# Step 1, odd tiles: the exponential and two evaluations of a later tile issued ahead of the copies of the kept columns

**Profiler page.** The page is one execution under the profiler, slowest core; times in us unless marked ns, Lnnn a source line. Parts: engine busy times, 40 slices in busy tenths (PEclk is TensorE's granted clock), DMA queues, the critical chain, the costliest instruction groups (busy, mean ns, idle before and its releaser), DMA issues.

```text
span 1553.8 us, 13659 instructions
## 1 busy us (share of the span) xinstructions
PE 1153.0 (74%) x4532; PEld 810.4 (52%) x4532; DVE 1222.7 (79%) x1946; ACT 561.1 (36%) x1244; POOL 235.7 (15%) x149
## 2 busy tenths in 40 slices
PE   3788798499684889990788468940980459999998
PEld 2456577377553644440455144520650447888887
DVE  2699878978795089998899789978999891777774
ACT  3455345145121257930567255640110123111110
POOL 0000010110110100210030002000110350544430
PEclk9989899799896999995899779975995789999999
DMA  5023110121100010120020001000020000122221
GB/s 163 1 95 109 68 69 38 44 69 44 56 8 5 14 55 34 68 76 26 0 69 34 34 1 68 35 34 1 28 82 0 25 0 1 58 92 91 75 81 37
DMA packets 22599, 73.22 MB, mean 47 GB/s; under 512 B 2897, under 2 KB 11025, under 8 KB 16369
## 3 DMA queue, kind: packets, MB, share of 16 engines
q1 hardware_dynamic: 16192, 60.86, 11.2%
q10 hardware_dynamic: 4608, 6.29, 1.1%
q0 software_dynamic: 1712, 5.12, 1.0%
HBM read 63.87 MB, written 8.39 MB: 47 GB/s over the span
## 4 chain that ended last, share of the span: by engine, by line
DVE 49%; PE 36%; ACT 6%; issue 6%; DVEq 1%; POOL 1%; DMA 1%; ACTq 0%; POOLq 0%
PE pM L1356 31%; DVE junk L862 14%; DVE low L904 4%; DVE top L906 4%; DVE low L960 3%; PE pL L1356 3%; DVE nmax L840 3%; PE pM L1466 2%; DVE low L944 2%; ACT u L525 1%; DVE em L969 1%; ACT ew L502 1%; DVE em L933 1%; DVE low L958 1%; DVE stats L801 1%
## 5 line engine op out<-in xcount | busy, mean ns | idle before, releaser
L1466 PE MATMUL pM<-ident,em 128*128 128x128 f32 x448 | 68.2, 303 | 275.2 <-DVE dinv L1153 274.2
L1356 PE MATMUL pM<-g,adjb 128*128 128x512 f32 x512 | 222.9, 592 | 0.5 <-ACT g L592 0.5
L560 ACT ACTIVATE emt<-pM 128x512 f32<-128x512 f32 x128 | 70.7, 596 | 413.9 <-PE pM L1466 413.9
L1466 PEld LDWEIGHTS pM<-ident,em 128*128 128x128 f32 x448 | 59.2, 156 | 291.3 <-DVE dinv L1153 282.0
L862 DVE SCALAR_TENSOR_TENSOR junk<-ew,cur 128x2048 uint8<-128x2048 f32 x88 | 203.2, 2363 | 3.7 <-issue 3.0
L1356 PEld LDWEIGHTS pM<-g,adjb 128*128 128x128 f32 x512 | 97.1, 190 | 117.7 <-issue 115.8
L1356 PE MATMUL pM<-r,emt 128*128 128x256 f32 x512 | 129.1, 408 | 8.7 <-ACT emt L560 8.7
L1356 PE MATMUL pM<-xc,emt 128*128 128x256 f32 x512 | 123.8, 396 | 3.4 <-ACT emt L560 2.4
L1356 PE MATMUL pM<-xc,adjb 128*128 128x257 f32 x512 | 120.2, 389 | 7.6 <-ACT ew L502 5.3
L1356 PEld LDWEIGHTS pM<-r,emt 128*128 128x128 f32 x512 | 103.6, 207 | 31.6 <-issue 9.3
L1356 PE MATMUL pM<-r,adjb 128*128 128x258 f32 x512 | 114.2, 380 | 1.2 <-issue 1.0
(11 more groups left out here) (299 smaller groups left out, 2006.4 us busy)
## 6 DMA issues: line engine op xcount, KB each, us to landing
adjb<-in_adjt SPq DMA_DIRECT2D x48, 1024.0 KB, 4.8
pu_spill<-pub ACTq DMA_DIRECT2D x16, 256.0 KB, 2.1
pub<-pu_spill SPq DMA_DIRECT2D x16, 256.0 KB, 5.1
r<-in_x SPq DMA_DIRECT2D x1, 2048.0 KB, 8.8
z_spill<-aux POOLq DMA_DIRECT2D x16, 128.0 KB, 2.1
xc<-z_spill POOLq DMA_DIRECT2D x1, 2048.0 KB, 9.4
g<-in_x SPq DMA_DIRECT2D x1, 2048.0 KB, 11.2
out_x<-ew ACTq DMA_DIRECT2D x16, 128.0 KB, 1.7
```

Source lines behind the costliest of these rows:

```text
L560: act.activation(emt[:, 4 * c:4 * c + 4, :], pT[1 - c % 2][:, :], ACT.Copy).then_inc(s_et, 1)
L1356: return pe.matmul(out, lhs, rhs, start=(k == 0), stop=(k == n - 1))
L1466: ins = pe.transpose(pT[1 - c % 2][:, m * P:(m + 1) * P], columns(em_of(T), T, i), ident[:, :])
```

**Timings so far.**

| what | value |
|---|---|
| time, median of 3 runs | 1555.92 us (1555.78 to 1555.95) |
| the profiled execution | 1556.02 us, its span 1553.8 us |
| TensorE busy (matmul) | 1153.0 us, 74% |
| VectorE busy | 1222.7 us, 79% |
| ScalarE busy | 561.1 us, 36% |
| GpSimd busy | 235.7 us, 15% |
| chain that ended last | VectorE 49%, TensorE 36%, ScalarE 6%, issue 6% |

**Task.**

```python
def _adj_from_feats(Xa, W1, W2, W3):
    logits = (Xa @ W1) @ W2 @ (Xa @ W3).T / TAU
    idx = jnp.argsort(-logits, axis=1)
    vals = jnp.take_along_axis(logits, idx, axis=1)
    csum = jnp.cumsum(jax.nn.softmax(vals, axis=1), axis=1)
    k_i = jnp.sum(csum < P_NUC, axis=1) + 1
    ...
    masked = jnp.where(keep, logits, -jnp.inf)
    return jax.nn.softmax(masked, axis=1)
...
for s in range(2):
    A = _adj_from_feats(Xa, W1, W2, W3)
    Xf = Rf @ Xf
    Xb = Rb @ Xb
    Xa = A @ Xa
    Z = Z + (Xf @ U1[s] + Xb @ U2[s] + Xa @ U3[s])
```

**Modification.** In the loop over the tiles of step 1, for odd u with a tile eight on (u = 1, 3, 5, 7), ScalarE issues the exponential of tile u + 8 and its evaluations 0 and 1 ahead of the four copies of tile u's kept columns. The evaluations 2 and 3 stay behind the copies, and 4 to 7 behind `a_scaled`. Even tiles keep their order.

```diff
             for u in range(NT):
+                early = 2 * (u % 2)
+                if u + 2 * G4 < NT and early:
+                    exps(NT + u + 2 * G4)
+                    evals(NT + u + 2 * G4, 0, early)
                 kept_columns(NT + u, 0, 4)
                 if u + 2 * G4 < NT:
-                    exps(NT + u + 2 * G4)
-                    evals(NT + u + 2 * G4, 0, EVALS // 2)
+                    if not early:
+                        exps(NT + u + 2 * G4)
+                    evals(NT + u + 2 * G4, early, EVALS // 2)
                 a_scaled(u)
                 if u + 2 * G4 < NT:
                     evals(NT + u + 2 * G4, EVALS // 2, EVALS)
```

**Predicted.** Two meeting chains bound the loop: TensorE through ScalarE's last evaluation to VectorE's first guess, and VectorE's own search and release. Tile terms +3.7, +1.6, -0.7 and +1.6 give +6.2 us: 1562.1 us, range 1558.3 to 1565.5.

**After the run.** Slower: a run takes 0.69% more time than it did.

The changed kernel took 1566.57 us (median of 5 runs, 1562.77 to 1566.92) against 1555.78 us before: ratio 1.0069, 95% interval 1.0053 to 1.0085, so 8 to 13 us slower. The profiled execution has a span of 1564.7 us, 10.9 us over that of before.

A forecast was written before the change was run, and what follows sets the result against it.

The forecast's parts named there:

- No work is removed, and ScalarE has no idle time where the work is put: Tiles 1, 3, 5 and 7: about 6.1 us of ScalarE work goes ahead of a copy, with no idle time to fill.
- TensorE gets about 3 us back: Odd tiles: TensorE no longer waits 2.69 us for the logits bank, nor the half microsecond beside it; about 3 us return.
- The clock falls in the longer wait: TensorE's product behind the late copy: longer idle time lowers the granted clock, 5.31 us not 3.69, so 1.6 us more.
- the way to the other side: Clock holds through the new wait, tile 1 regains its delay, tile 6 starts without a slow spell (-2.5 us): 1554.5 us.
- Tile 1, +3.7 us: Tile 1: +3 delay and +1.6 clock, minus about 1 that the slow logits product behind the old wait cost: +3.7 us.
- Tile 3, +1.6 us, the clock alone: Tile 3: only the clock counts, as ScalarE does the same work in another order: +1.6 us.
- Tile 5 hidden by TensorE's wait for VectorE, -0.7 us: Tile 5: delay hidden by TensorE's 3.97 us wait for the release; the shorter wait keeps the clock up: -0.7 us.
- Tile 7, +1.6 us: Tile 7: +1.6 us, and everything behind shifts along.

**Why the forecast had the direction right and the size wrong.**

The main cause of the 10.7 us (8 to 13) is TensorE's clock. In tiles 1, 3, 5 and 7 an exponential and two evaluations, 6.1 us of ScalarE's time, stand ahead of a copy that TensorE waits for. Its wait grows from 0.64 to 6.69 us, the granted clock falls in it, and the product behind it reads 0.57 to 0.65 and takes 5.6 to 6.3 us in place of 3.69. With the wait filled with 14 throwaway products, and nothing else changed, the product took 3.72 us at a clock of 1.00 and the kernel had a ratio of 1.0004 to the kernel before, +0.6 us (-1.4 to +2.5). In the traces the changed loop had grown by 9.5 us, and 7.4 of them are gone with the wait filled: 2.5 us in tile 1, 2.1 in tile 3 and 2.7 in tile 7. The delay of the copies at full clock accounts for the rest, 1.4 us in tile 1 and 0.6 us in tile 3. Another 1.4 us between the two profiled executions lie outside the changed loop and aren't explained.

The Trainium skill, "TensorE: Matmul & The Clock Gate", section "HAM oscillation — how this bites in real kernels", describes this: a wait between bursts of matrix products lets the clock fall, each burst behind such a wait starts at the lower clock, and the price comes with every repetition. By that rule all four tiles pay; the trace agrees, with products of 6.16, 5.76, 5.59 and 6.32 us.

Point by point:

- *No work is removed, and ScalarE has no idle time where the work is put.* Right. In tile 7 the copy started 6.1 us behind the exponential, and nothing shortened behind it.
- *TensorE gets about 3 us back, as it no longer waits for the exponential to free the logits bank.* Right: 2.9 us in tile 1, whose logits now start without a wait. With the exponential alone early one wait of 2.6 us stands in place of the old one of 2.7 us, and the kernel is unchanged (ratio 0.9997, 0.9982 to 1.0011).
- *The clock falls in the longer wait.* Right in kind; **this is the step that failed, in size.** The forecast put the price at 1.6 us a tile, read from a product that took 5.31 us behind 3.97 us of idle time. The four products measured 2.5, 2.1, 1.9 and 2.6 us more. The row read was the second in its slow spell: the transposes ahead of it had already taken 1.97 us in place of 1.03. The whole spell cost 0.94 + 1.62 = 2.56 us, and the forecast itself counted it as 2.5 us when it weighed the way to the other side. In the odd tiles the transposes run ahead of the wait, so the product bears all of it. Over tiles 1, 3 and 7 the term was 2.4 us too small, the largest part of what the forecast missed.
- *Tile 1, +3.7 us: a delay of 3, 1.6 for the clock, less about 1 for the slow logits behind the old wait.* Measured +4.0 us in the changed kernel and +4.1 us with tiles 1 and 5 alone changed. That the total is close is in part luck. The terms measured 3.2, 2.5 and 1.7 us: the logits took 3.06 us before and 1.73 after, and the half product behind them 3.98 and 3.62. Two terms were too small, with opposite signs.
- *Tile 3, +1.6 us, the clock alone.* Measured +2.7 us, of which 2.1 us are the longer product. The other 0.6 us was missing from the sum: ScalarE finished its two remaining evaluations before TensorE's second half product and waited 0.57 us for it, where four evaluations had covered that time before.
- *Tile 5 hidden by TensorE's wait for VectorE, -0.7 us through a better clock in tile 6.* Half right. VectorE's release of the next pair wasn't delayed, but TensorE began tile 6 2.9 us behind that release, in place of 0.2 us, and the better clock only made up for the late start: to the row maximum in tile 6 it is +0.1 us together.
- *Tile 7, +1.6 us.* Measured +2.6 us, the product's own 2.63 us. With tiles 3 and 7 alone changed the product was 1.9 us longer, and a faster tile 6 hid it.
- *The way to the other side, a clock that holds.* Through 6.69 us it never held, in eight tiles of three kernels. Through 2.58 us it held in all four odd tiles.

With the measured +4.0, +2.7, +0.1 and +2.6 us in place of +3.7, +1.6, -0.7 and +1.6, the sum is 9.4 us in place of 6.2: 1555.9 + 9.4 = 1565.3 us, against 1566.57 us measured. The 1.3 us between them are of the size of what lies outside the changed loop, which stays open.

It wasn't tried to fill the waits of the kernel before, which has slow spells of its own.

**What to carry to other kernels.**

Work moved ahead of what another engine waits for is paid twice: once as delay, and once more when TensorE's wait grows long enough for its clock to fall. Price the second part from the whole slow spell in a trace, from the first instruction after the wait until durations are back to normal, not from the one instruction that resembles yours. To prove such a cause, fill the wait with throwaway products into a bank that is about to be overwritten: the delay stays, the clock doesn't fall, and the difference is the clock's share. Read it tile by tile, as slow spells elsewhere in the kernel can move between the traces: here a spell of 1.6 us appeared in a tile that the edit didn't touch.

**What the runs showed of the hardware.**

A wait of 2.58 us on TensorE left the clock at 1.00 in all four odd tiles of the kernel with only the exponential early. Yet in the kernel before, a wait of 2.69 us between the transposes and the logits was followed by a fall in some tiles and not in others. The same tile can differ between traces: tile 2's eight logits products took 1.9 us in the kernel before and in the changed one, and 3.5 us with the waits of tiles 1, 3, 5 and 7 filled. Behind tile 1's wait, in the kernel before, this is the window over the logits products:

```profile
786.00:789.00 3.00, 3.00 (x8) 1.28 (x9) 2.96 (x3) 3.00 (x3) 0.00 (x0) 0.56 0.00 0
```

The fall can also come after the engine has resumed. With tiles 3 and 7 alone changed, tile 6's transposes ran at full speed behind a wait of 2.95 us, and the product behind them was slow:

```profile
972.92 1.09 PE L1471 MATMUL pM<-ident,em 128*128 128x128 f32 x8 [2.95 <-DVE dinv L1158]
...
974.36 5.38 PE L1361 MATMUL pM<-r,emt 128*128 128x256 f32 x16 [0.34 <-ACT emt L560]
```

The Trainium skill says on the same page, section "What's actually happening", that "the default state is throttled, and activity releases the throttle". The windows agree that TensorE's own work counts, and not its neighbour's: VectorE was busy all through the wait in which the clock fell (6.46 of 6.60 us) and through the one in which it held (2.46 of 2.50 us), and with TensorE itself busy in the long wait the clock stayed at 1.00.

Fillers of 6.2 us per odd tile cost nothing that the runs can tell: the product behind them waited 0.55 us for its copy, where it had waited 0.64 us before the change.
